# One transpose for the inner keys' block of both heads and both sequences in an attention block

**Profiler page.** One profiled execution on the slowest core, in us unless ns is written; L12 is line 12 of the kernel. 1 busy time (PEld: TensorE's weight loads), 2 busy tenths in 40 slices (PEclk: granted clock), 3 DMA queues, 4 the chain that ended last, 5 costly groups with the idle time before them and its releaser, 6 DMA issues.

```text
span 1174.3 us, 32940 instructions
## 1 busy us (share of the span) xinstructions
PE 1155.2 (98%) x9624; PEld 946.5 (81%) x9624; DVE 911.2 (78%) x3638; ACT 1008.5 (86%) x3045; POOL 839.0 (71%) x1468
## 2 busy tenths in 40 slices
PE   8999999999999999999999999999999999998998
PEld 7778888888888888888888888888888888876776
DVE  6777777777777777777777777777778777857996
ACT  6888888888988888988889888889888888876886
POOL 6787867777777768677777777686777777765653
PEclk9999999999999999999999999999999999999999
DMA  6100000000000000000000000000000000000111
GB/s 185 55 1 3 2 0 0 0 0 0 0 0 0 0 0 0 0 0 0 0 0 0 0 0 0 0 0 0 0 0 0 0 0 1 2 1 16 39 36 54
DMA packets 13107, 11.58 MB, mean 10 GB/s; under 512 B 657, under 2 KB 10385, under 8 KB 13073
## 3 DMA queue, kind: packets, MB, share of 16 engines
q1 hardware_dynamic: 13072, 11.16, 3.2%
HBM read 6.96 MB, written 4.19 MB: 10 GB/s over the span
## 4 chain that ended last, share of the span: by engine, by line
PE 89%; DVE 7%; ACT 2%; issue 1%; POOL 1%; DVEq 0%; POOLq 0%; ACTq 0%
PE bank L614 18%; PE bank L582 17%; PE bank L596 14%; PE bank L194 13%; PE bank L195 11%; PE bank L196 11%; DVE xn L1009 3%; PE bank L593 2%; DVE o_lo L991 1%; ACT work L799 1%; DVE stats L997 1%; DVE x_all L1207 1%; PE bank L521 1%; PE bank L547 1%; PE bank L661 0%
## 5 line engine op out<-in xcount | busy, mean ns | idle before, releaser
L354 POOL TENSOR_SCALAR work<-work,inv_sum 128x192 f32<-128x192 f32 (+1 forms) x1024 | 451.6, 461 | 233.0 <-DVE inv_sum L1030 230.4
L799 ACT ACTIVATE work<-work,row_min 128x192 f32<-128x192 f32 (+1 forms) x1024 | 482.1, 473 | 119.7 <-DVE row_min L1021 119.7
L1021 DVE CUSTOM_DVE_ANT_0 work<-bank,mask 128x192 f32<-128x192 f32 (+1 forms) x1024 | 333.4, 387 | 140.2 <-PE bank L582 138.4
L614 PE MATMUL bank<-work,v 128*64 128x256 f32 (+1 forms) x2048 | 222.9, 360 | 1.0 <-ACT work L829 1.0
L596 PE MATMUL bank<-ident,work 128*128 128x128 f32 x1536 | 216.5, 272 | 0.0
L596 PEld LDWEIGHTS bank<-ident,work 128*128 128x128 f32 x1536 | 183.5, 140 | 17.3 <-issue 0.3
L799 ACT ACTIVATION_READ_ACCUMULATOR work<-work,row_min 128x1 f32 x1024 | 194.2, 190 | 0.0
L614 PEld LDWEIGHTS bank<-work,v 128*64 128x64 f32 x2048 | 136.3, 137 | 61.2 <-issue 2.4
L365 POOL TENSOR_TENSOR o_lo<-o_f,o_hi 128x512 fp32r<-128x512 f32 x128 | 165.5, 1293 | 10.7
L582 PE MATMUL bank<-k_hi,q_hi 64*128 64x192 f32 (+1 forms) x1024 | 158.3, 304 | 2.1 <-DVE q_lo L992 0.7
L582 PE MATMUL bank<-k_lo,q_hi 64*128 64x192 f32 (+1 forms) x1024 | 144.3, 276 | 0.0
(11 more groups left out here) (147 smaller groups left out, 2348.7 us busy)
## 6 DMA issues: line engine op xcount, KB each, us to landing
out<-x_all SPq DMA_DIRECT2D x16, 256.0 KB, 2.3
x_all<-in_wgt SPq DMA_DIRECT2D x2, 448.0 KB, 4.7
x_all<-in_wgt SPq DMA_DIRECT2D x2, 256.0 KB, 4.5
late_raw<-in_wot SPq DMA_DIRECT2D x1, 512.0 KB, 6.2
late_raw<-in_fw SPq DMA_DIRECT2D x2, 256.0 KB, 6.7
x_all<-in_x SPq DMA_DIRECT2D x2, 128.0 KB, 2.3
x_all<-in_x SPq DMA_DIRECT2D x1, 256.0 KB, 6.4
x_all<-in_wgt SPq DMA_DIRECT2D x2, 64.0 KB, 2.0
```

The lines of the kernel that those rows point to most:

```text
L354: last = pool.tensor_scalar(a, a, inv_sum[:, s % 4, 2 * hd + i:2 * hd + i + 1], 1.0, ALU.mult, ALU.mult)
L614: last = pe.matmul(dst, v[:, 2 * b + j, head:head + HEAD_DIM], src, start=j == 0, stop=j == 1)
L799: last = act.activation(a, a, ACT.Exp, bias=row_min[:, s % 4, n:n + 1], scale=-1.0, accum_out=row_sum[:, s % 4, n:n + 1])
L1021: last = dve.tensor_tensor_reduce(out=probs[:, s % 4, PROBS_OFF[hd][i]:PROBS_OFF[hd][i] + KEYS[i]], in0=s_ps[s % 2][hd][:, M_OFF[i]:M_OFF[ ...
```

**Timings so far.**

| what | before |
|---|---|
| time, median of 3 | 1177.69 us |
| the profiled execution, its own time | 1176.08 us |
| its span in the trace | 1174.3 us |
| TensorE busy (PE) | 1155.2 us, 98% |
| VectorE (DVE) / ScalarE (ACT) / GpSimd (POOL) busy | 911.2 / 1008.5 / 839.0 us |
| chain of work that ended last | PE 89%, DVE 7%, ACT 2%, issue 1%, POOL 1% |
| granted TensorE clock, mean | 0.995 |
| transposes of probabilities, L596 and L593 | 1536 and 256 |
| transposed probabilities out of PSUM, L1067 (128x384) | 256, mean 548 ns |
| the same for the shared block, L1069 (128x128) | 148 from 300 to 900 us, mean 281 ns |
| busiest slices | TensorE at 9 tenths or more in almost all 40 |

**Computes.**

```python
# _L0_attn_ref on _layernorm(x); 16 heads of 64, WINDOW = 64
h = jax.nn.silu(x @ W1.T + b1) @ W2.T + b2
q, k, v = jnp.split(h @ Wg.T + bg, 3, axis=-1)          # each 32 x 16 x 256 x 64
dots = jnp.einsum('bhid,bhjd->bhij', q, k) * HEAD_DIM ** (-0.5)
mask = j >= i + WINDOW                                  # i, j: query and key, 0..255
attn = jax.nn.softmax(jnp.where(mask, -jnp.inf, dots), axis=-1)
out = jnp.einsum('bhij,bhjd->bhid', attn, v)            # then @ Wo.T + bo
# x = x + attention(layernorm(x)); x = x + ffn(layernorm(x)), a 128-512-128 GELU net
```

**Modification.** The two sequences of a unit now share one transpose for the inner keys. For the second sequence the two halves of each 128 queries are exchanged, so that its queries 64 to 127 (which see the inner keys) lie on partitions 0 to 63. GpSimd writes the normalised inner keys of those rows into the first sequence's tile, and one 128 x 128 transpose of that tile serves two heads and two sequences: 13 transposes in a unit. The exchange is made in the q projection, whose three products of 512 columns become three of 256 (first sequence) and three of 256 (second, read in exchanged order); a second mask with exchanged halves is made at the start; the output projection's result is put back in order as it leaves PSUM, in two instructions instead of one. Normalising the second sequence takes six GpSimd instructions instead of four. VectorE copies the shared block once for the two sequences (128 x 256 values) instead of once for each.

```diff
@@ GpSimd, normalise(g, s)
                 pool.wait_ge(inv_ready, g + 1)
+                if s % 2:
+                    pool.wait_ge(norm_done, g)
...
-                        a = probs[:, s % 4, PROBS_OFF[hd][i]:PROBS_OFF[hd][i] + KEYS[i]]
-                        last = pool.tensor_scalar(a, a, inv_sum[:, s % 4, 2 * hd + i:2 * hd + i + 1], 1.0,
-                                                  ALU.mult, ALU.mult)
+                        scale = inv_sum[:, s % 4, 2 * hd + i:2 * hd + i + 1]
+                        at = PROBS_OFF[hd][i]
+                        if s % 2 and i == 0:
+                            inner = slice(P + hd * WINDOW, P + (hd + 1) * WINDOW)
+                            pool.tensor_scalar(probs[0:WINDOW, s % 4 - 1, inner], probs[0:WINDOW, s % 4, inner],
+                                               scale[0:WINDOW], 1.0, ALU.mult, ALU.mult)
+                            a = probs[:, s % 4, at + hd * WINDOW:at + hd * WINDOW + P]
+                        else:
+                            a = probs[:, s % 4, at:at + KEYS[i]]
+                        last = pool.tensor_scalar(a, a, scale, 1.0, ALU.mult, ALU.mult)
@@ GpSimd, before the first group
             hi_part(w_hi[:, W_V:W_V + 512], w_raw[:, W_V - W_G:W_V - W_G + 512], wv_hi_ready)
+            pool.wait_ge(mask_drawn, 1)
+            pool.wait_ge(wv_hi_ready, 1)
+            for half in range(2):
+                last = pool.tensor_scalar(mask_turned[half * WINDOW:(half + 1) * WINDOW, :, :],
+                                          mask[P - WINDOW - half * WINDOW:P - half * WINDOW, :, :], 1.0, 1.0,
+                                          ALU.mult, ALU.mult)
+            last.then_inc(masks_ready, 1)
+            pool.wait_ge(masks_ready, 1)
@@ TensorE, the q projection
-                    split_product(pe, ps[:, :], w_parts(at), (h_hi[:, :], h_lo[:, :])).then_inc(
-                        q_done if kind == "q" else k_done, 1)
+                    if kind == "k":
+                        split_product(pe, ps[:, :], w_parts(at), (h_hi[:, :], h_lo[:, :])).then_inc(k_done, 1)
+                    else:
+                        split_product(pe, ps[:, seq(0)], w_parts(at), (h_hi[:, seq(0)], h_lo[:, seq(0)]))
+                        split_product(pe, by_half(ps[:, seq(1)]), w_parts(at), (
+                            swapped(h_hi[:, seq(1)]), swapped(h_lo[:, seq(1)]))).then_inc(q_done, 1)
@@ TensorE, transposes
+                if b:
+                    pe.transpose(s_ps[1][1][:, slice(*T_SHARED)], probs[:, s % 4 - 1, P:2 * P], ident[:, :])
                 for hd in range(2):
-                    if hd:
-                        pe.transpose(s_ps[b][1][:, 0:P], own[:, P:2 * P], ident[:, :])
-                    for n, j, i in ((0, 1, 1), (1, 0, 1), (1, 0, 0)):
-                        at = PROBS_OFF[hd][i] + (P * j, (P * (1 - j), WINDOW)[1 - i])[hd]
-                        last = pe.transpose(s_ps[b][hd][:, SEQ * n + P * i:SEQ * n + P * (i + 1)],
-                                            own[:, at:at + P], ident[:, :])
+                    for j, i in ((1, 1), (0, 1), (0, 0)):
+                        at, to = PROBS_OFF[hd][i] + (P * j, (P * (1 - j), WINDOW)[1 - i])[hd], T_OFF[b][j, i]
+                        last = pe.transpose(s_ps[b][hd][:, to:to + P], own[:, at:at + P], ident[:, :])
                     last.then_inc(t_done, 1)
@@ ScalarE, projection_out
-                identity(y[:, :], o_ps[:, :], B_O).then_inc(y_ready, 1)
+                identity(y[:, seq(0)], o_ps[:, seq(0)], B_O)
+                identity(by_window(y[:, seq(1)])[:, ::-1, :], by_window(o_ps[:, seq(1)]), B_O).then_inc(y_ready, 1)
@@ VectorE, probs_t_out
-                dve.tensor_copy(probs_t[:, b, 1, P:], s_ps[b][1][:, P:])
-                shared = s_ps[b][1][:, PT_FROM:P].rearrange("p (r c) -> p r c", r=1).broadcast_to([P, 2, WINDOW])
-                dve.tensor_tensor(probs_t[:, b, :, PT_FROM:P], shared, own_half[:, :, :],
-                                  ALU.mult).then_inc(pt_ready[1], 1)
+                last = dve.tensor_copy(probs_t[:, 1, slice(*PT_COPIED[b])], s_ps[b][1][:, slice(*T_SPAN[b])])
+                if b:
+                    shared = s_ps[1][1][:, slice(*T_SHARED)].rearrange("p (r c) -> p r c", r=1).broadcast_to([P, 2, P])
+                    last = dve.tensor_tensor(probs_t[:, :, slice(*PT_SHARED)], shared, own_half[:, :, :], ALU.mult)
+                last.then_inc(pt_ready[1], 1)
```

More of the change, by code:

```diff
@@ L56 @@
 PT_FROM = P - WINDOW
+T_OFF = ({(1, 1): P, (0, 0): 2 * P, (0, 1): 3 * P}, {(0, 1): 0, (0, 0): P, (1, 1): 2 * P})
+T_SPAN = ((P, 4 * P), (0, 3 * P))
+T_SHARED = (3 * P, 4 * P)
+PT_COPIED = ((4 * P, 7 * P), (0, 3 * P))
+PT_SHARED = (3 * P, 4 * P)
+PT_KEYS = (((5 * P, 7 * P), (4 * P - WINDOW, 5 * P)), ((0, 2 * P), (2 * P, 4 * P - WINDOW)))
+PV_TO = (((0, SEQ), (WINDOW, SEQ)), ((0, SEQ), (0, SEQ - WINDOW)))
 PROBS_OFF = ((0, 2 * KEYS[0]), (KEYS[0], 2 * KEYS[0] + KEYS[1]))
@@ L92, in preln_block @@
         probs = work[:, 0:8 * 512].rearrange("p (r c) -> p r c", r=4)
-        probs_t = work[:, 8 * 512:12 * 512].rearrange("p (r h c) -> p r h c", r=2, h=2)
+        probs_t = work[:, 8 * 512:12 * 512].rearrange("p (h c) -> p h c", h=2)
         ident = sb("ident", [P, P])
-        own_half = sb("own_half", [P, 2, WINDOW])
+        own_half = sb("own_half", [P, 2, P])
         mask = sb("mask", [P, 2, sum(KEYS)])
+        mask_turned = sb("mask_turned", [P, 2, sum(KEYS)])
         stats = sb("stats", [P, BLOCKS, 6])
@@ L145, in preln_block @@
         zeros_ready, consts_ready, bias_ready = sem("zeros_ready"), sem("consts_ready"), sem("bias_ready")
-        mask_zero, masks_ready = sem("mask_zero"), sem("masks_ready")
+        mask_zero, mask_drawn, masks_ready = sem("mask_zero"), sem("mask_drawn"), sem("masks_ready")
         w12_hi_ready, w12_ready = sem("w12_hi_ready"), sem("w12_ready")
@@ L208, in swapped, with own_mask @@
             return by_half(a)[:, :, ::-1, :]
+        def own_mask(b, hd, i):
+            return (mask_turned if b else mask)[:, hd, M_OFF[i]:M_OFF[i] + KEYS[i]]
         def w_parts(at, n=P):
@@ L435, in _ @@
                                               pattern=[[-1, WINDOW]], channel_multiplier=1)
-            last.then_inc(masks_ready, 1)
+            last.then_inc(mask_drawn, 1)
             def hi_part(dst, src, done):
@@ L611, in values @@
                             head = (2 * p + hd) * HEAD_DIM
-                            dst = pv_ps[hd * HEAD_DIM:(hd + 1) * HEAD_DIM, b * SEQ + PT_FROM * j:(b + 1) * SEQ]
-                            src = probs_t[:, b, hd, (SEQ, PT_FROM)[j]:(2 * SEQ, SEQ)[j]]
+                            to = slice(b * SEQ + PV_TO[b][j][0], b * SEQ + PV_TO[b][j][1])
+                            dst, src = pv_ps[hd * HEAD_DIM:(hd + 1) * HEAD_DIM, to], probs_t[:, hd, slice(*PT_KEYS[b][j])]
                             last = pe.matmul(dst, v[:, 2 * b + j, head:head + HEAD_DIM], src,
@@ L661, in keep_warm, with first_order, first_high, first_low @@
                     pe.matmul(o_ps[:, 0:P], y[:, 0:P], y[:, 0:P], start=True, stop=True)
-            def first_high(ps, w, a, hi_own, b):
+            def first_order(a, turn):
+                return swapped(a) if turn else by_half(a)
+            def first_high(ps, w, a, hi_own, b, turn=False):
                 pe.wait_ge(hi_own, 1)
-                pe.matmul(ps[:, seq(b)], w[0], a[0][:, seq(b)], start=True, stop=False)
-                pe.matmul(ps[:, seq(b)], w[1], a[0][:, seq(b)], start=False, stop=False)
-            def first_low(ps, w, a, own, done, b):
+                dst, src = by_half(ps[:, seq(b)]), first_order(a[0][:, seq(b)], turn)
+                pe.matmul(dst, w[0], src, start=True, stop=False)
+                pe.matmul(dst, w[1], src, start=False, stop=False)
+            def first_low(ps, w, a, own, done, b, turn=False):
                 pe.wait_ge(own, 1)
-                pe.matmul(ps[:, seq(b)], w[0], a[1][:, seq(b)], start=False, stop=True).then_inc(done, 1)
+                pe.matmul(by_half(ps[:, seq(b)]), w[0], first_order(a[1][:, seq(b)], turn), start=False,
+                          stop=True).then_inc(done, 1)
             def first_transposes(b, own, done):
@@ L707, in _ @@
                 for ps, at, _ in products:
-                    first_high(ps, w_parts(at), h_parts, hi_own, b)
+                    first_high(ps, w_parts(at), h_parts, hi_own, b, b == 1 and at == W_G)
                 for ps, at, done in products:
-                    first_low(ps, w_parts(at), h_parts, own, done, b)
+                    first_low(ps, w_parts(at), h_parts, own, done, b, b == 1 and at == W_G)
             group(0, first=True)
@@ L828, in probs_t_out @@
                 act.wait_ge(t_done, g * 2 + 1)
-                act.copy(probs_t[:, b, 0, P:], s_ps[b][0][:, P:]).then_inc(pt_ready[0], 1)
+                act.copy(probs_t[:, 0, slice(*PT_COPIED[b])], s_ps[b][0][:, slice(*T_SPAN[b])]).then_inc(pt_ready[0], 1)
```

(4 more changed lines are left out.)

**Estimate beforehand.** The prediction took TensorE, busy 98% of the span, to bound the kernel through all 128 units. 1177.7 - 15.1 (transposes) + about 1 us (start, end, small waits) gave 1163.5 us, range 1158 to 1172.

**Effect.** The kernel now needs 0.58% less time.

The changed kernel takes 1169.09 us (median of nine runs, 1168.2 to 1173.77) against 1176.11 us for the kernel before in the same rounds (1175.13 to 1178.67). The ratio is 0.9942, 95% interval 0.9929 to 0.9956: faster by 7.0 us where 14.2 were forecast.

A forecast was written before the change was run, and what follows sets the result against it.

The forecast's parts named there:

- one transpose less on the engine that bounds the kernel: TensorE, every unit: one transpose of 14 goes, 15.1 us over 128 units.
- The price of a transpose: TensorE: 14 transposes of a unit take 1.65 us, 0.118 us each, 15.1 us over 128 units.
- The split is free: TensorE, q projection: six 256-column products, 0.11 us apart, cost no more than three of 512, 0.23 us apart.
- Small waits: Start, end and small waits together: about 1 us added to the whole time.
- The second mask falls into GpSimd's idle stretch: GpSimd at the start: about 2 us of mask work, once, fits the idle 3.06 us before 11.77 us.
- GpSimd's dearer normalising fits into its waiting: GpSimd, each unit: about 0.5 us more fits its 1.9 us wait for inverse sums.
- VectorE gains 0.15 us a unit: VectorE, each unit: two copies of 281 ns become one of about 0.41 us, gaining about 0.15 us.
- The strongest way to end slower: Three exchanged q products: read or weight loads cost 0.08 us each, 31 us in all, giving 1193 us; chance of slower 0.06.

**Why the gain came, and why it was half of what was forecast.**

**Main cause of the gain: one transpose less on the engine that bounds the kernel, right.** The kernel took 1169.09 us instead of 1176.11 because TensorE, busy 98% of the span, makes 13 transposes a unit instead of 14. The stage of the transposes fell from 1.446 to 1.337 us, and with the shared transpose made twice it was 1.446 again and the kernel took 1181.93 us. A transpose costs about all its 0.109 us in seven of eight units. The gain was half of the forecast because the transpose was priced 8% too high and several costs on TensorE's path came in above the 1 us allowed for them. The traces have 9.3 us between the 15.1 taken for the transposes and the 5.8 gained.

**The price of a transpose, mis-sized.** The prediction took 15.1 us, from 1.65 us for 14 transposes, 0.118 each. That stretch ran from the first weight load of the transposes (505.55 us) to the weight load behind them (507.20). The first load lies 0.23 us ahead of its matmul (505.78), under the last q product, and the load behind only 0.03 us ahead of its own (507.23), so the stretch is 0.20 us too long. From matmul start to matmul start a transpose less is worth 0.109 us, 13.9 us over 128 units.

**"The split is free", wrong.** The prediction compared distances read to a hundredth, twice 0.11 against 0.23 us. Over 112 units the q and k stage grew from 1.496 to 1.512 us, 2.0 us over 128 units. With the q projection whole it was 1.496 again and the kernel took 1166.1 us; with six products that don't exchange anything it stayed at 1.511 and the kernel took 1168.7 us. So three products more, with their weight loads, cost about 5 ns each in the mean. It isn't a fixed price: the stage grew by 0.017 to 0.020 us in six units of a group, by 0.010 in the seventh and by 0.002 in the fourth, and no run shows why. The Trainium skill, "TensorE: Matmul & The Clock Gate", section "Wait — 56ns, not 53.3ns?", gives matmuls back to back a fixed cost of about 2.5 ns each beside their columns at the full clock. An estimate from it for three more is 7.5 ns a unit, 1 us in all, half of the measured 16 ns, but here each product brings a weight load too. The measurement decides.

**Small waits, forecast at about 1 us with the start and the end, mis-sized.** In the seventh unit of each group TensorE was already waiting a little for ScalarE's copy of the transposed probabilities before it could write the second sequence's scores: that stage took 1.664 us there and about 1.58 in the other units. The unit ahead is the shortest (7.506 us before), which is probably why ScalarE is furthest behind there; no run tests that. TensorE now comes 0.1 us sooner and waits that much longer: the scores' stage of that unit grew to 1.776 us, and the gain of 0.11 us is lost once in each of 16 groups, 1.8 us. The unit is as long with 14 transposes (7.85 us) as with 13 (7.865).

**"The second mask falls into GpSimd's idle stretch", right about GpSimd and wrong about the time.** The two copies took 2.00 us between 9.03 and 11.03 us, where GpSimd had been idle. But while they ran, a VectorE instruction of the first group's chain, whose two inputs lie in SBUF, took 0.93 us instead of 0.43, and the next such one 0.60 instead of 0.43, together 0.67 us. The first scores started at 15.43 us instead of 14.69; without the copies at 14.74. The Trainium skill, "SBUF — State Buffer", section "SBUF: two separate sides", says that a VectorE instruction with two SBUF inputs and a GpSimd instruction that reads SBUF need the same pair of ports, and that the one which comes second waits. The trace agrees: with the copies gone the first of them took 0.43 us. An engine's idle stretch is free only if it has what else it takes.

**GpSimd's dearer normalising fits into its waiting, right.** It costs 0.46 us a unit (0.5 forecast). With the q projection whole a unit took 7.970 us, and with GpSimd's further instructions and the second mask left out as well 7.967.

**VectorE gains 0.15 us a unit, mis-sized.** The lengths are as estimated, one copy of 412 ns for two of 281. But successive instructions of VectorE overlap in the profile by 0.08 to 0.09 us here, and from the first start to the last end the copies of a unit shrank from 1.41 to 1.34 us, 0.07 us. VectorE's whole busy time fell by 4.6 us only. It is the same slip as with the transposes, lengths added up where distances count. It did no harm: VectorE has 7% of the chain of work that ended last, before and after.

**The sum.** The two traces differ by 5.8 us:

| term | us |
|---|---|
| transposes, 0.109 x 128 | -13.9 |
| three more q products, 0.016 x 128 | +2.0 |
| wait for ScalarE's copy in the seventh unit, 0.112 x 16 | +1.8 |
| output projection and tasks, 0.011 x 128 | +1.4 |
| first group: it ends 1.35 us later instead of 0.54 sooner | +1.9 |
| from the last group to the end: span 5.8 us shorter, where the last group began 6.26 sooner and should have won 0.54 more | +1.0 |
| sum | -5.8 |

The 0.54 is eight units of 0.068. The first three terms were tested by taking away or adding one thing. Of the first group's 1.9 us the mask's copies account for about 1.1 by two traces, one execution each: group 1 started at 82.90 us with them and at 81.84 without, and TensorE's mean clock from 20 to 40 us was 0.83 in both. Only the 0.7 us by which the first scores move is borne out by the other traces. The 0.011 us of the last stage stay open. The mean stayed between 1.860 and 1.867 with every edit, against 1.854 before, and in the fourth unit part of the growth lies in a product that the change doesn't touch (the last one of a filler task took 0.328 us to the next start instead of 0.317, and 0.328 in every other kernel of this study). The strongest way to end slower was that the exchanged read or the extra weight loads cost 0.08 us a product. The exchanged read doesn't cost anything measurable, and the loads come to the 5 ns above.

**What to carry to other kernels.**

On an engine that is busy all the time, price what is taken away from start to start of the matmuls, not from a weight load to a weight load, and average over many units before calling a swap of instructions free: 5 ns a product were 2 us here. A gain on the bounding engine ends where the next engine's wait begins. Look behind the shortest of the repeated units for a wait that is already there, for that unit pays nothing. An engine's instructions overlap in the profile, so that two lengths added up claim more than the engine can give back. An idle stretch of GpSimd at the start was not free while VectorE had a chain of two-input instructions to run.

**What the runs showed of the hardware that was not expected.**

Single executions of the changed kernel differ by 5.6 us, more than any effect but the transposes', and TensorE's granted clock goes with it. Of its nine runs the four of 1168.2 to 1168.55 us had a mean clock of 0.995, and the one of 1173.77 us had 0.992. The trace shows where the clock falls from 2.4 to 1.2 GHz: in the first group, at the very end (a mean of 0.82 in the last 4.5 us after), and where attention hands over to the feed-forward part and TensorE waits for one result after the other. Stretches of 5 us there, first before, then after (busy us of PE, PEld, DVE, ACT, POOL; then the granted clock, DMA share, GB/s):

```profile
1060.00:1065.00 5.00, 2.13 (x8) 1.58 (x9) 4.69 (x8) 3.25 (x6) 2.27 (x3) 0.84 0.00 0
1065.00:1070.00 5.00, 4.88 (x20) 3.62 (x18) 1.97 (x11) 2.16 (x5) 1.21 (x2) 0.82 0.01 2
```

```profile
1054.00:1059.00 5.00, 3.19 (x9) 2.40 (x10) 5.00 (x11) 3.12 (x6) 1.76 (x2) 0.53 0.00 0
1059.00:1064.00 5.00, 4.76 (x19) 3.51 (x18) 1.56 (x8) 2.04 (x4) 1.21 (x2) 0.79 0.01 3
```

In both traces TensorE had sat idle in pieces of 0.8 to 2.2 us around the fall. After, more of the handover ran at 1.2 GHz. The same products took 0.63 us each there instead of 0.40, and nine of them in a row, from the first start to the start of what follows, took 3.66 us before and 3.97 after, so about 0.3 us of the last term of the sum is that. From 1040 to 1100 us the mean clock was 0.97 before and with the shared transpose made twice, and 0.94 in all five kernels with 13 transposes. In the first group it went the other way in some runs. With the whole q projection the clock was at 2.4 GHz from 30 to 40 us, where it had averaged 0.76 and 0.90 in the two halves before and 0.87 and 0.79 after, and group 1 started at 80.79 us instead of 82.90. With six products not exchanged it started at 80.70 us, although there the q stage is as long as after the change. So some 2 us at the start come and go without the edits in question, and the 3.0 us by which the whole q projection beat the change are not all its own. There is one trace of each kernel, so whether it is the change that lengthens the slow stretch at the handover stays open.
